# The third layer's long convolution as products with banded tap matrices, its taps made in the first layer's cross attention

### What is the reference?

```python
def _L2_attn_ref(u, A, B, C, D, log_dt):          # u: (8, 256, 256), normalised x
    L = min(seq_len, 64)
    dt = jnp.exp(log_dt)
    A_bar = jnp.exp(A[:, None] * dt[None, :])
    A_powers = A_bar[None, :, :] ** jnp.arange(L)[:, None, None]
    K = jnp.einsum('md,ldk,dk->lk', C, A_powers, B)     # 64 taps of every channel
    # y[t] = sum over l of K[l] * u[t + 31 - l], by Fourier transforms
    y = conv_full[:, (L - 1) // 2:(L - 1) // 2 + seq_len, :]
    return y + D[None, None, :] * u
...
x = x + _L0_xattn_ref(_layernorm(x, axis=-1), ctx_1024, ctx_1024, ...)   # linear attention, causal, 16 heads
...
x = x + _L2_attn_ref(_layernorm(x, axis=-1), L2_attn_A, L2_attn_B, L2_attn_C, L2_attn_D, L2_attn_log_dt)
x = x + _L2_xattn_ref(_layernorm(x, axis=-1), ctx_1024, ctx_1024, mask_Bx1xS2_ik0)
```

### What was edited?

The convolution is taken token first. x is normalised into `xn`, and two products with matrices of ones on an antidiagonal turn the order of the tokens in each tile and in its halves (`tiles`, `moved`). For each of 256 channels, four products with 128x32 pieces of a banded matrix of taps and 16 columns (one for each tile of tokens) give the convolution, 32 outputs of each tile at a time, and VectorE adds each bank of 32 channels to x. The banded matrices are loaded from rows in DRAM, in which each channel's 64 taps lie between 64 zeros on either side: partition p of a channel is the run of 64 values (256 bytes) that begins at p. The rows are made in the first layer's cross attention: GpSimd forms exponents and products, ScalarE the powers, VectorE the sums, in four chunks, one a sequence, and SyncE stores them. All of the old body of `layer2_attn` that is shown above goes, which isn't repeated here; lines of the new normalisation, the same as in `normalise`, are cut.

```diff
@@ -37,6 +37,7 @@
+TAPS, TAP_GROUPS = 64, 4
...
+        self.tap_rows = nc.dram_tensor("conv_taps", [KD, P, 3 * TAPS], F32).ap()
...
@@ -2007,162 +2009,124 @@
...
+    nc = c.nc
+    L, W = TAPS, D // TAP_GROUPS
+    PER_BANK = BLK // NT
+    tiles = c.xT[:].rearrange("p k n -> p (k n)").rearrange("p (t d) -> p t d", d=D)
     with ExitStack() as stack:
         sb = c.tiles(stack, "L2a")
+        band = [sb(f"band{g}", [P, W, L]) for g in range(TAP_GROUPS)]
+        moved = sb("moved", [P, B, TB + 1, D])
+        stats, mv, rstd, floor = sb("stats", [P, NT, 6]), sb("mv", [P, NT, 2]), sb("rstd", [P, NT, 2]), sb("floor", [P, 1])
+        xn = [sb(f"xn{i}", [P, 4, D]) for i in range(2)]
+        flip = sb("flip", [P, 2, P])
+        low, high = slice(0, P // 2), slice(P // 2, P)
+        flip_bank = lambda n, kind, i: c.banks[n % 2 * 4 + 2 * kind + i]
+        of_halves = lambda n, i, half: flip_bank(n, 1, i)[half, :].rearrange("p (t d) -> p t d", t=TB)
         sig = Signals(nc, "L2a")
         with nc.Block() as block:
+            @block.sync
+            def _(sp):
+                sp.dma_start(flip[:], c.dram["flips"]).then_inc(sig("flip"), 16)
+                rows = c.tap_rows.tensor
+                for g in range(TAP_GROUPS):
+                    sp.dma_start(band[g][:], bass.AP(rows, g * 3 * L * W, [[1, P], [3 * L, W], [1, L]])).then_inc(sig(f"band{g}"), 16)
+                for g in range(TAP_GROUPS):
+                    sp.wait_ge(sig(f"band{g}"), 16)
+            @block.gpsimd
+            def _(pool):
+                nc.gpsimd.memset(moved[high, :, 0, :], 0.0).then_inc(sig("edges"), 1)
+                nc.gpsimd.memset(moved[low, :, TB, :], 0.0).then_inc(sig("edges"), 1)
+            @block.vector
+            def _(dve):
+                vec = nc.vector
+                ch = Chain(dve, sig("dve_chain"))
+                vec.memset(floor[:], 1e-5).then_inc(sig("floor"), 1)
...
+                for n in range(NBLK // 2, NBLK):
+                    dve.wait_ge(sig("flipped"), n + 1)
+                    for i in range(2):
+                        vec.tensor_copy(moved[high, 2 * n + i, 1:TB + 1, :], of_halves(n, i, high)).then_inc(sig("moved_dve"), 1)
+                for q in range(8):
+                    dve.wait_ge(sig("convolved"), q + 1)
+                    xs = c.x[:, :, q * PER_BANK:(q + 1) * PER_BANK]
+                    vec.tensor_tensor(xs, xs, c.banks[q][:].rearrange("p (d t) -> p t d", t=NT), ALU.add)
 
             @block.scalar
             def _(act):
+                a = nc.scalar.activation
...
+                def take(n):
+                    act.wait_ge(sig("flipped"), n + 1)
+                    for i in range(2):
+                        b = 2 * n + i
+                        a(tiles[:, TB * b:TB * b + TB, :].rearrange("p t d -> p (t d)"), flip_bank(n, 0, i)[:], ACT.Copy).then_inc(sig("moved_act"), 1)
+                        a(moved[low, b, 0:TB, :], of_halves(n, i, low), ACT.Copy).then_inc(sig("moved_act"), 1)
+                        if n < NBLK // 2:
+                            a(moved[high, b, 1:TB + 1, :], of_halves(n, i, high), ACT.Copy).then_inc(sig("moved_act"), 1)
...
+                for n in range(NBLK):
...
+                    take(n)
 
             @block.tensor
             def _(pe):
+                pe.wait_ge(sig("flip"), 16)
+                for n in range(NBLK):
+                    pe.wait_ge(sig("normed"), n + 1)
+                    if n >= 2:
+                        pe.wait_ge(sig("moved_act"), 6 * (n - 1))
+                    for kind in range(2):
+                        for i in range(2):
+                            last = nc.tensor.matmul(flip_bank(n, kind, i)[:], flip[:, kind, :],
+                                                    xn[n % 2][:, 2 * i:2 * i + 2, :].rearrange("p t d -> p (t d)"), start=True, stop=True)
+                    last.then_inc(sig("flipped"), 1)
+                as_it_lies = lambda d: tiles[:, :, d]
+                before = lambda d: moved[:, :, 0:TB, d]
+                behind = lambda d: moved[:, :, 1:TB + 1, d]
+                quarters = [(before, 1), (as_it_lies, 0), (as_it_lies, 1), (behind, 0)]
+                pe.wait_ge(sig("moved_act"), 5 * NBLK)
+                pe.wait_ge(sig("moved_dve"), NBLK)
+                pe.wait_ge(sig("edges"), 2)
+                for d in range(D):
+                    g, j = divmod(d, W)
+                    if j == 0:
+                        pe.wait_ge(sig(f"band{g}"), 16)
+                    at = d % PER_BANK * NT
+                    for q, (window, half) in enumerate(quarters):
+                        taps = band[g][:, j, half * L // 2:(half + 1) * L // 2]
+                        last = nc.tensor.matmul(c.banks[d // PER_BANK][q * L // 2:(q + 1) * L // 2, at:at + NT], taps, window(d),
+                                                start=True, stop=True)
+                    if d % PER_BANK == PER_BANK - 1:
+                        last.then_inc(sig("convolved"), 1)
         sig.clear()
         sig.close()
 
@@ -2393,12 +2357,31 @@
...
+        L, START, CHUNKS, SPAN = TAPS, (TAPS - 1) // 2, 4, TAPS // 4
+        t_cm, t_bm, t_am, t_power = sb("t_cm", [P, KD, L]), sb("t_bm", [P, KD, L]), sb("t_am", [P, L]), sb("t_power", [P, L])
...
+        t_la = [sb(f"t_la{i}", [P, SPAN, L]) for i in range(CHUNKS)]
+        t_ex = [sb(f"t_ex{i}", [P, SPAN, L]) for i in range(CHUNKS * KD)]
+        taps, t_zeros = sb("taps", [P, KD, L]), sb("t_zeros", [P, KD, L])
+        tap_loads = [(t_cm[:], w["L2a_c"]), (t_bm[:], w["L2a_b"]), (t_dvec[:], w["L2a_d"]), (t_ldt[:], w["L2a_ldt"]),
+                     (t_power[:], w["iota64"]), (t_am[:], row("L2a_a").to_broadcast([P, L]))]
...
+                          (ones[:], w["tri_strict_ones"][:, 1, :])] + tap_loads)
         sig = Signals(nc, "L0x_z")
         with nc.Block() as block:
+            @block.tensor
+            def _(pe):
+                for kd in range(KD):
+                    last = nc.tensor.matmul(c.banks[0][:, 0:L], ones[:], t_cm[:, kd, :], start=(kd == 0), stop=(kd == KD - 1))
+                last.then_inc(sig("c_sum"), 1)
+            @block.scalar
+            def _(act):
+                nc.scalar.activation(t_ldt[:], t_ldt[:], ACT.Exp)
             @block.gpsimd
             def _(pool):
                 for k2_ in k2:
@@ -2409,6 +2392,9 @@
                 nc.vector.tensor_scalar(nbq[:], bq[:], -1.0, None, ALU.mult)
                 for e in range(2):
                     nc.vector.tensor_scalar(bvt[:, e, :], bv[:], twin[:, e:e + 1], None, ALU.mult)
+                dve.wait_ge(sig("c_sum"), 1)
+                nc.vector.tensor_tensor(t_cm[:], c.banks[0][:, 0:L].unsqueeze(1).to_broadcast([P, KD, L]), t_bm[:], ALU.mult)
+        sig.clear()
         sig.close()
         sig = Signals(nc, "L0x")
         with nc.Fori(0, B // ROWS) as turn:
@@ -2421,6 +2407,16 @@
 
                 total = ROWS * STEPS
                 heads = lambda gi: [8 * (gi // 2) + 2 * d + gi % 2 for d in range(G)]
+                @block.sync
+                def _(sp):
+                    sp.wait_ge(sig("tap_zeros"), 1)
+                    rows = c.tap_rows.rearrange("k p t -> p k t")
+                    sp.dma_start(rows[:, :, 0:L], t_zeros[:]).then_inc(sig("tap_rows"), 16)
+                    sp.dma_start(rows[:, :, 2 * L:3 * L], t_zeros[:]).then_inc(sig("tap_rows"), 16)
+                    sp.wait_ge(sig("taps"), 1)
+                    sp.dma_start(rows[:, :, L:2 * L], taps[:]).then_inc(sig("tap_rows"), 16)
+                    sp.wait_ge(sig("tap_rows"), 48)
 
                 @block.tensor
                 def _(pe):
@@ -2544,6 +2540,10 @@
                         a(ek[:], ek[:], ACT.Exp).then_inc(sig("exp_k"), 1)
                         if r + 2 < ROWS:
                             cut(r + 2)
+                        if r < CHUNKS:
+                            act.wait_ge(sig("tap_exponents"), r + 1)
+                            for kd in range(KD):
+                                a(t_ex[KD * r + kd][:], t_la[r][:], ACT.Exp, scale=t_ldt[:, kd:kd + 1]).then_inc(sig("tap_powers"), 1)
 
                 @block.gpsimd
                 def _(pool):
@@ -2558,8 +2558,25 @@
                             last = nc.gpsimd.tensor_copy(own(k2[r % 2][:, :, e, :]), own(k[r % 2][:]))
                         last.then_inc(sig("k2"), 1)
 
+                    def tap_exponents(i):
+                        part = t_power[:, i * SPAN:(i + 1) * SPAN]
+                        tt(t_la[i][:], part.unsqueeze(2).to_broadcast([P, SPAN, L]), t_am[:].unsqueeze(1).to_broadcast([P, SPAN, L]),
+                           ALU.mult).then_inc(sig("tap_exponents"), 1)
+                    def tap_products(i):
+                        for kd in range(KD):
+                            n = KD * i + kd
+                            pool.wait_ge(sig("tap_powers"), n + 1)
+                            tt(t_ex[n][:], t_ex[n][:], t_cm[:, kd, :].unsqueeze(1).to_broadcast([P, SPAN, L]),
```

(94 more changed lines are left out.)

### What does the profiler show before the change?

The page is one execution under the profiler, slowest core; times in us unless marked ns, Lnnn a source line. Parts: engine busy times, 40 slices in busy tenths (PEclk is TensorE's granted clock), DMA queues, the critical chain, the costliest instruction groups (busy, mean ns, idle before and its releaser), DMA issues. The chain is left out here.

```text
span 3654.6 us, 55905 instructions
## 1 busy us (share of the span) xinstructions
PE 2993.3 (82%) x19541; PEld 2146.1 (59%) x19541; DVE 2168.8 (59%) x5126; ACT 1682.0 (46%) x3760; POOL 515.1 (14%) x521
## 2 busy tenths in 40 slices
PE   6999999999786896687888654596699869997797
PEld 5777777776565585465665323344498445555585
DVE  6776677766576334888566777896411483443323
ACT  6666666665421232665666263403233335555221
POOL 2111101110101422000000000000111003333422
PEclk8999999999898899799999776798799889999799
DMA  3111111111000486000000000000687100000486
GB/s 121 44 41 35 44 36 44 47 33 47 18 1 21 164 294 203 14 2 15 16 10 2 26 0 0 3 0 12 216 305 268 49 34 30 25 25 13 168 262 211
DMA packets 109524, 264.87 MB, mean 72 GB/s; under 512 B 16928, under 2 KB 71456, under 8 KB 104384
## 3 DMA queue, kind: packets, MB, share of 16 engines
q1 hardware_dynamic: 92896, 229.01, 18.8%
q0 software_dynamic: 8688, 23.78, 1.7%
q10 hardware_dynamic: 7664, 8.51, 0.7%
HBM read 213.72 MB, written 47.54 MB: 71 GB/s over the span
## 5 line engine op out<-in xcount | busy, mean ns | idle before, releaser
L2974 ACT ACTIVATE L0a_ex<-bank,L0a_nb 128x128 f32<-128x128 f32 x512 | 145.2, 367 | 124.0 <-PE bank L2903 123.4
L3240 DVE TENSOR_TENSOR L0a_ru<-bank,L0a_um 128x512 f32<-128x512 f32 x128 | 88.2, 689 | 176.1 <-PE bank L2895 161.7
L1481 DVE CUSTOM_DVE_ANT_0 L3x_s<-bank,L3x_bias 128x512 f32<-128x512 f32 x128 | 87.1, 681 | 177.4 <-PE bank L1257 177.4
L1428 POOL TENSOR_TENSOR L3x_p<-L3x_p,L3x_rsum 128x512 f32<-128x512 f32 x128 | 130.6, 1039 | 415.7 <-DVE L3x_rsum L1499 415.7
L3231 DVE SCALAR_TENSOR_TENSOR L0a_xf<-L0a_xc,L0a_conv,L0a_xf 128x256 f32<-128x256 f32 x432 | 178.7, 481 | 9.2 <-ACT L0a_xf L3036 7.7
L3152 POOL TENSOR_TENSOR L0a_sum_sq<-L0a_sum_sq,L0a_sq 128x512 f32<-128x512 f32 x56 | 74.1, 1323 | 695.5 <-ACT L0a_sq L3071 695.5
L2113 PE MATMUL bank<-L2a_half,L2a_diag 128*128 128x512 f32 x328 | 143.3, 598 | 26.7 <-ACT L2a_diag L2096 26.7
L2817 PE MATMUL bank<-x_feat,L0a_wx 128*128 128x256 f32 x576 | 137.9, 391 | 3.7 <-ACT L0a_xc L3023 3.7
L2903 PE MATMUL bank<-L0a_ru,L0a_vm 128*128 128x512 f32 x256 | 136.0, 614 | 0.0
L2860 PE MATMUL bank<-x_feat,L0a_wz 128*128 128x256 f32 x512 | 119.1, 383 | 9.2 <-DVE L0a_yacc L3331 6.2
L1481 DVE CUSTOM_DVE_ANT_0 L1x_s<-bank,L1x_bias 128x256 f32<-128x256 f32 x256 | 92.7, 419 | 56.2 <-PE bank L1257 41.1
(11 more groups left out here) (713 smaller groups left out, 7903.0 us busy)
## 6 DMA issues: line engine op xcount, KB each, us to landing
L2f_wt<-in_L2f_w SPq DMA_DIRECT2D x23, 2180.0 KB, 10.3
L0f_wt<-in_L0f_w SPq DMA_DIRECT2D x39, 898.0 KB, 6.6
L3f_wt<-in_L3f_w SPq DMA_DIRECT2D x39, 768.0 KB, 5.3
L0a_wx<-in_L0a_wx SPq DMA_DIRECT2D x72, 256.0 KB, 3.1
L0a_wz<-in_L0a_wz SPq DMA_DIRECT2D x32, 512.0 KB, 4.2
context_keys_values<-L2f_zeros ACTq DMA_DIRECT2D x32, 256.0 KB, 4.2
L0f_xs<-rows_by_expert SPq DMA_DIRECT2D x39, 128.5 KB, 3.4
L3f_xs<-rows_by_expert SPq DMA_DIRECT2D x39, 128.5 KB, 3.0
```

What stands on the lines that cost most here:

```text
L1428: nc.gpsimd.tensor_tensor(p_, p_, rsum[g // n % 2][:, g % n, :].to_broadcast([P, NK]), ALU.mult).then_inc(sig("divided"), 1)
L1481: ins = vec.tensor_tensor_reduce(out=s[:, at:at + nk], in0=bank[:, at:at + nk], in1=bias[r % 2][:, e, :], scale=-scale, scalar=3e38, op0=A ...
L2974: last = a(ex[g % 3][:, j, b * P:(b + 1) * P], bank[:, at:at + P], ACT.Exp, bias=nb[r % 2][:, b, h:h + 1])
L3240: rv.empty(vec.tensor_tensor(ru[g % 2][:], bank[:].rearrange("p (j t) -> p j t", j=2), um[:].unsqueeze(1).to_broadcast([P, 2, T]), ALU.mult))
```

### How long did it take before?

| what | before |
|---|---|
| measured time, median of 3 (lowest to highest) | 3648.68 us (3645.71 to 3651.74) |
| span of the profiled execution | 3654.6 us |
| TensorE products, busy | 2993.3 us, 82% |
| TensorE weight loads, busy | 2146.1 us, 59% |
| VectorE, busy | 2168.8 us, 59% |
| ScalarE, busy | 1682.0 us, 46% |
| GpSimd, busy | 515.1 us, 14% |
| cross attention of the first layer, 985 to 1180 us: products, VectorE, ScalarE, GpSimd busy | 148.77, 128.96, 47.75, 20.74 us |
| convolution with VectorE's chains, 2336 to 2412 us: products, VectorE busy; granted clock | 75.38, 73.12 us; 0.97 |
| one load of 128x32 weights (L2482), mean duration of its record | 114 ns |

### What was predicted before the run?

VectorE was taken to bound the old convolution, TensorE's small products the new one. From 3649 us, 121 saved there and 11 added in the cross attention gave 3539, raised to 3546 us for the slower clock; range 3520 to 3600.

### Faster or slower?

The edit saved 2.7% of the run time.

| what | before | after |
|---|---|---|
| median (lowest to highest), same chip | 3648.04 us (3645.71 to 3651.74) | 3553.71 us (3548.99 to 3555.85) |
| span of the profiled execution | 3654.6 us | 3553.3 us |
| the convolution's stage, to the next block's first instruction | 204.3 us | 93.2 us |
| the eight sequences of the cross attention | 174.5 us | 196.0 us |

The ratio is 0.9729, with a 95% interval of 0.971 to 0.9748. The convolution gave 111.1 us and the cross attention took 21.5 us back, 89.6 us in all. The spans differ by 101.3 us. Of the rest, 7.6 us lie in a later expert block, which took 284.4 us in the trace before, with one wait of TensorE of 4.7 us, and 276.8 us after; the traces of the experiments have 275 to 278 us.

The account below looks back on a forecast made before the run.

Parts of the forecast that it names:

- VectorE's chains of multiply-adds set the end: Third layer's convolution before the change: VectorE sets the end of a 204 us stage, 41.17 us for its first 31 multiply-adds.
- 121 were forecast: Third layer's convolution: with taps and chains removed the stage takes 83 us, which saves 121 us.
- the slower clock: Whole kernel: the sum of 3539 us was raised to 3546 us, leaning to TensorE's lower clock.
- I take 62 us, a mixture: Convolution's 1024 small products on TensorE: 51 us at full clock, 90 us at the low one, 62 us taken.
- hidden behind the products: Convolution's loads of 32,768 runs of 256 bytes: 36 us, begun with the normalisation, adding no time beside TensorE's products.
- Normalisation with two more products per block and their copies, about 19 us: Start of the changed convolution stage, before the products with the taps: about 19 us in all.
- I charge 11 us: First layer's cross attention: taking over the taps' work, with VectorE's sums of 2 times 4.42 us, costs 11 us.
- GpSimd and ScalarE have room: First layer's cross attention: these two engines can take their part of the taps' work; no separate size given.
- TensorE is busy in parallel and ends earlier: Third layer's convolution before the change: TensorE works beside VectorE and finishes before it in the 204 us stage.
- The way to slower, products too short to overlap, about 3710 us: Convolution's products run one after another at 114 ns a record, 233 us; chance of slower by over 0.2%: 0.05.

### Why was the prediction right in the sum and wrong in three of its terms?

The forecast was 3546 us with a range of 3520 to 3600; the kernel took 3553.71. The main cause was seen: in the convolution VectorE's chains of multiply-adds set the end, 41.17 us for 31 of them, and with them, TensorE's long products and the making of the taps gone from it the stage fell from 204.3 to 93.2 us. That is 111.1 us saved where 121 were forecast. The cross attention, which now makes the taps, grew by 21.5 us where 11 were forecast. The two make -89.6 us, and the medians differ by -94.3. The two terms fell short by 20.4 us together. The forecast came nearer because 7 us had been added to its sum for "the slower clock", which were worked out from no row, and because stages that the change leaves alone came out shorter; that much is luck.

- *"I take 62 us, a mixture" of loads at the high and the low clock.* The products took 63.3 us, so the size was right, but by luck and not for that reason. The forecast took the loads' own pace for the limit, 25 to 44 ns a record. In fact TensorE's products were busy only 33.2 of the 63.3 us. With 4 columns instead of 16 in each product, and the clock at 0.52, they took the same 63.3 us. The limit is the stream of instructions: 16 packets of 16 KB for 1024 products of four instructions each, about 3.7 us a packet, during which TensorE has some 2 us of work. The Trainium skill, in Runtime: NRT & Kernel Launch, Instruction fetch mechanics, says that instructions come in blocks of 16 KiB, 256 instructions each, and that the next block is fetched while the current one executes. The trace agrees: the packets have that size, and a packet starts about 1.1 us after a piece of 64 products began. The same section calls the cost of a new block mostly hidden; here it isn't, with 30.1 us of idle TensorE in 16 stretches.
- *The band loads are "hidden behind the products".* Their size was right: 8.4 MB at the 217 GB/s of the trace is 38.7 us, where 36 were worked out from the small loads of the stage before, and no product waited for a band. But with only the first of the four bands loaded the products took 58.3 us: the loads cost 5 us by delaying the instruction packets. What failed is that hidden was taken for free.
- *"Normalisation with two more products per block and their copies, about 19 us".* It was 27.4 us. With 12 us for the normalisation this left 7 us for the turning products and the copies. TensorE's 16 turning products of 512 columns take 18.3 us in the windows below, at a granted clock of 0.76. They start 4.9 us after the stage does, and one block's statistics wait behind ScalarE's copies, so that VectorE idles 5.53 us and TensorE 2.04 us between them; 2.1 us more pass before the first product with the taps, for the last copies. TensorE's parts add up to the 27.4 us. The band loads aren't the reason: with only the first band loaded it was 27.4 us again. The rest is read from the trace; no run took it apart.

Windows from the stage's start to the first product after, and the timeline of that wait:

```profile
2310.80:2338.20 27.40, 18.33 (x32) 7.42 (x32) 14.74 (x53) 13.99 (x29) 3.59 (x2) 0.76 1.27 213
```

```profile
2325.33 0.30 ACT L2078 ACTIVATE L2a_rstd<-L2a_mv,L2a_floor 128x4 f32<-128x4 f32 x1
2325.90 1.38 DVE L2060 TENSOR_SCALAR L2a_xn<-x_res,L2a_mv,L2a_rstd 128x256 f32<-128x256 f32 x4 [5.53 <-ACT L2a_rstd L2080]
...
2327.34 3.68 PE L2109 MATMUL bank<-L2a_xn,L2a_flip 128*128 128x512 f32 x4 [2.04 <-DVE L2a_xn L2060]
```

- *"I charge 11 us" for the tap work in the cross attention.* It was 21.5 us; with all tap work left out the eight sequences of the cross attention took 174.5 us, as before the change. The charge counted VectorE's sums, about 9 us, as if one more microsecond of VectorE were one more of the whole. The sums stood ahead of the addition that frees a bank, so TensorE's longest wait for it grew from 2.0 to 4.3 us, and the granted clock fell from 0.91 to 0.86. With the same sums moved into a wait that VectorE has for ScalarE the sequences took 179.5 us and the kernel 3535.64 us. The step that failed is the price by busy time instead of by place.
- *"GpSimd and ScalarE have room".* By busy time they have, but VectorE was slower beside some of GpSimd's work. In the trace after, a `tensor_scalar` of 512 elements that takes 0.43 us in most sequences took 2.30 us and ended just after two of GpSimd's products did:

```profile
1019.92 4.69 POOL L2570 TENSOR_TENSOR L0x_t_ex<-L0x_t_ex,L0x_t_cm 128x1024 f32<-128x1024 f32 x2
...
1022.59 2.30 DVE L2611 TENSOR_SCALAR L0x_den<-L0x_den 128x512 f32<-128x512 f32 x1
```

  Three such are 4.7 us longer together (2.30, 1.31 and 2.35 us instead of 0.43). With the sums moved three took 2.22, 2.01 and 2.02 us, 5.0 us longer together, just what the eight sequences then kept above 174.5 us. That they are the cause isn't shown: TensorE's time without a product was no longer there than with all tap work left out (36.4 and 37.0 us), while its products were busy 143.09 instead of 137.49 us, at a granted clock of 0.90 instead of 0.91.
- *"TensorE is busy in parallel and ends earlier"*, of the convolution before. That holds for the second half of the channels, where TensorE waited 10.18 us for VectorE at the end. In the first half VectorE, its chains done, waited 0.74 us for TensorE, so both set that end. It cost the forecast nothing, as the change removes the work of both:

```profile
2409.27 0.69 DVE L2144 TENSOR_TENSOR L2a_y<-L2a_even,bank 128x512 f32<-128x512 f32 x1 [0.74 <-PE bank L2113]
...
2491.70 3.65 PE L2106 MATMUL bank<-ident,L2a_y 128*128 128x128 f32 x16 [10.18 <-DVE L2a_y L2149]
```

- *The way to slower, products too short to overlap, about 3710 us.* It didn't happen: the products ran side by side, some 16 ns a record. It came into sight where a kernel mixed products of 64 and 32 weight columns; they ran one after another and took 140.4 us.

### What carries over to other kernels?

A long run of small products can be limited by how fast its instructions come: compare TensorE's work in 256 instructions with the 3.7 us that a packet of them took here. Where the work is less, products that are faster don't help; fewer instructions should, though no run here shows it, as the one kernel with fewer products mixed two widths. Work put into an engine with room is priced by what waits behind it there: the same sums on VectorE cost 16.5 us less two groups of heads later, in a wait that was there anyway. Where an engine's busy time stays and a stage grows, look for the bank or buffer whose release moved.

### What did the runs show of the hardware that was not expected?

- Instruction packets of 16 KB came about every 3.7 us while the products ran: each started some 1.1 us after the 64 products before it had begun, and the products that followed it began some 2.5 us later. Beside loads that ran at 217 GB/s the first two idle stretches were 3.29 and 4.74 us instead of 1.4 to 2.0 us.
- Products of 128x32 weights and 16 columns in bursts take about 16 ns a record (128 records in some 2.1 us), less than the 25 ns a record of loads of that size for products of 128 columns in the cross attention; with products of 64 and of 32 weight columns in turn it is 91 ns (140.4 us for 1536 records), at a granted clock that stayed at 0.51 although TensorE was never idle.
- Runs of 256 bytes that begin 4 bytes after one another were loaded at 217 GB/s, 18.9 ns a packet on each of sixteen engines.
